# One order of work for every batch tile, and a fourth table read whole, in a recommendation tower

### What is the reference?

```python
# ids: 2048 x 32; tables of 64 floats a row: 3 of 125000 rows, 6 of 12500, 11 of 1250, 12 of 1000
e = jnp.stack([tbl_0[ids[:, 0]], ..., tbl_31[ids[:, 31]]], axis=1)   # 2048 x 32 x 64
s = jnp.sum(e, axis=-1)                                              # 2048 x 32
z = s[:, ROW] * s[:, COL]                                            # all 496 pairs of fields
h = jnp.concatenate([z, dense_ctx], axis=1)                          # 2048 x 512
h = jnp.maximum(h @ W_top1 + b_top1, 0.0)                            # 512 x 512
h = jnp.maximum(h @ W_top2 + b_top2, 0.0)                            # 512 x 256
y = h @ W_top3                                                       # 256 x 1
```

### What was edited?

A fourth table is scanned, from tile 5 on; gathers fall from 12 to 10 in each of tiles 5, 6 and 7 (114 to 108). All steps run in one order. From step 2 on the other fields' sums stand behind the third layer, without filler matmuls; the scan look-up stands ahead of the wait for h1. From step 3 on VectorE weighs h2 ahead of the scans and the gather sum of the same step. PLAN says how many scan pieces VectorE reduces at four places of a step: ahead of the scan picks, ahead of the gather sum, behind its split, and at the end.

```diff
-SCANNED = GATHERED[:-4:-1]
-FIRST_TILE = [2, 3, 4]
+SCANNED = GATHERED[:-5:-1]
+FIRST_TILE = [2, 3, 4, 5]
-PLAN = [(0, 7, 2, 0), (3, 2, 2, 2), (4, 3, 2, 0)]
+PLAN = [(0, 7, 2, 0), (2, 7, 2, 1), (2, 2, 2, 0), (2, 4, 2, 1)]
...
-        def ps_first(t, n):
-            if t <= EARLY:
-                return (ps_h1[0][:, 0:TB], ps_h1[1][:, 0:TB], ps_h2[:, 0:TB], ps_s[:, TB:2 * TB])[n]
-            return ps_h1[n // 2][:, n % 2 * TB:(n % 2 + 1) * TB]
+        def ps_first(n):
+            return (ps_h1[0], ps_h1[1], ps_h2, ps_s)[n][:, n // 3 * TB:(n // 3 + 1) * TB]
... ScalarE
-            for t in range(EARLY):
+            for t in range(TILES - 2):
...
-            for t in range(EARLY, TILES - 2):
-                first_units(t, 0)
-                if t > EARLY:
-                    copy_results(t - 1, t)
-                first_units(t, 1)
-                copy_sums(2 * t + 3, small_sums)
-                copy_right(t + 1, 0)
-                copy_sums(2 * t + 4, other_sums)
-                second_units(t, 0)
-                copy_right(t + 1, 1)
-                second_units(t, 1)
... VectorE
-            for t in range(EARLY):
-                onehot_at, gather_at, split_at, end_at = PLAN[t]
+            for t in range(TILES - 2):
+                onehot_at, gather_at, split_at, end_at = PLAN[t] if t < len(PLAN) else (0, 0, 0, 0)
                 build_onehot(t + 2)
                 if SCANS[t + 1]:
                     build_scan_onehot(t + 1)
...
                 pick_rows(t + 2, 2)
+                if t >= EARLY:
+                    weigh_units(t)
                 sum_pieces(gather_at)
                 sum_gathered(t + 1, 0)
                 split_gathered(t + 1)
                 sum_pieces(split_at)
                 multiply_pairs(t + 1, 1)
                 sum_pieces(end_at)
-            for t in range(EARLY, TILES - 2):
-                build_onehot(t + 2)
-                if t > EARLY:
-                    weigh_units(t - 1)
-                build_scan_onehot(t + 1)
-                pick_scan_rows(t + 1)
-                sum_gathered(t + 1, 0)
-                split_gathered(t + 1)
...
-            weigh_units(t - 2)
             build_scan_onehot(t)
+            pick_scan_rows(t)
             clear_gathered(t)
             sum_gathered(t, 0)
             split_chunk(0)
-            pick_scan_rows(t)
... TensorE (first_layer and second_layer go; step takes their place in every step)
-            def early_step(t):
+            def step(t):
+                look_up_scanned(t + 1)
                 pe.wait_ge(h1_ready, (t + 1) * KT)
-                look_up_scanned(t + 1)
                 sums_of_small(t + 1)
...
                 first_layer_part(t + 1, 0, (0, 1))
                 first_layer_part(t + 1, 1, (0, 1))
-                third_layer_units(t)
-                pe.wait_ge(y_copied, t + 1)
-                first_layer_part(t + 1, 2, (0, 1))
-                keep_busy(ps_s[:, 0:TB], sel_pair[:, 0, 0, :], sums_t[:, :], 30 if t == 0 else 10)
-                sums_of_others(t + 1)
-                pair_factors(t + 1, 1)
+                if t < EARLY:
+                    third_layer_units(t)
+                else:
+                    third_layer(t)
+                if t < EARLY - 1:
+                    pe.wait_ge(y_copied, t + 1)
+                    first_layer_part(t + 1, 2, (0, 1))
+                    keep_busy(ps_s[:, 0:TB], sel_pair[:, 0, 0, :], sums_t[:, :], 30 if t == 0 else 10)
+                    sums_of_others(t + 1)
+                    pair_factors(t + 1, 1)
+                else:
+                    sums_of_others(t + 1)
+                    pe.wait_ge(y_copied, t + 1)
+                    first_layer_part(t + 1, 2, (0,))
+                    pair_factors(t + 1, 1)
+                    first_layer_part(t + 1, 2, (1,))
                 first_layer_part(t + 1, 3, (0, 1))
                 pe.wait_ge(z_ready, t * 3 + 6)
...
-            first_layer(t - 1)
+            look_up_scanned(t)
+            pe.wait_ge(h1_ready, t * KT)
             sums_of_small(t)
             sums_of_others_chunk(0)
```

More of the change, by code:

```diff
@@ L486, in first_units @@
                 for k in (2 * i, 2 * i + 1):
-                    act.activation(h1[:, k, :], ps_first(t, k), ACT.Relu, bias=b1_sb[:, k:k + 1]
+                    act.activation(h1[:, k, :], ps_first(k), ACT.Relu, bias=b1_sb[:, k:k + 1]
                                    ).then_inc(h1_ready, 1)
@@ L558, in _ @@
             first_units(t - 1, 0)
-            copy_results(t - 2, t - 1)
             first_units(t - 1, 1)
@@ L910, in first_layer_part @@
                 for k in ks:
-                    last = pe.matmul(ps_first(t, n), W1_sb[:, k, n * P:(n + 1) * P], z[:, t % 2, k, :],
+                    last = pe.matmul(ps_first(n), W1_sb[:, k, n * P:(n + 1) * P], z[:, t % 2, k, :],
                                      start=(k == 0), stop=(k == KT - 1))
@@ L969, in early_step @@
                 first_layer_part(t + 1, 3, (2, 3)).then_inc(h1_in_psum, 1)
[L971 to L985, removed]
             def spread_blocks(q):
@@ L1066, in _ @@
             first_layer_part(0, 3, (2, 3)).then_inc(h1_in_psum, 1)
[L1067 to L1072, removed]
+            for t in range(TILES - 2):
+                step(t)
             t, b = LAST, 1
```

### Where does the old version spend its time?

The page is one execution under the profiler, slowest core; times in us unless marked ns, Lnnn a source line. Parts: engine busy times, 40 slices in busy tenths (PEclk is TensorE's granted clock), DMA queues, the critical chain, the costliest instruction groups (busy, mean ns, idle before and its releaser), DMA issues.

```text
span 178.1 us, 2670 instructions
## 1 busy us (share of the span) xinstructions
PE 147.6 (83%) x999; PEld 109.2 (61%) x999; DVE 111.4 (63%) x201; ACT 57.6 (32%) x120; POOL 116.9 (66%) x118
## 2 busy tenths in 40 slices
PE   0844399997985879858488888999999899999795
PEld 0411277765754657536365566787687578779683
DVE  3799995866885968079979376763782476214000
ACT  3799602033200233121221223321422332151452
POOL 1777777778777777777777787787777777600000
PEclk9999999999999999999999999999999999999999
DMA  5999999999999999999994108620301111100000
GB/s 182 342 376 385 375 379 384 315 342 345 378 385 376 373 318 371 376 350 330 313 316 104 22 22 294 195 56 22 102 18 25 30 29 26 28 1 0 0 4 0
DMA packets 18945, 36.94 MB, mean 207 GB/s; under 512 B 4916, under 2 KB 8276, under 8 KB 18932
## 3 DMA queue, kind: packets, MB, share of 16 engines
q1 hardware_dynamic: 14960, 32.90, 53.8%
q0 software_dynamic: 3648, 3.74, 7.8%
q10 hardware_dynamic: 324, 0.12, 0.4%
HBM read 36.58 MB, written 0.17 MB: 206 GB/s over the span
## 4 chain that ended last, share of the span: by engine, by line
POOL 59%; issue 18%; PE 17%; DMA 3%; ACT 2%; DVE 1%
POOL gathered L452 59%; PE ps_h1a L1098 3%; PE ps_h L936 2%; PE ps_h1b L911 2%; PE ps_s L936 2%; PE ps_h1a L911 2%; DMA index<-in_ids_rows 2%; DMA gathered<-in_tbl,index 1%; PE ps_h L1107 1%; PE ps_s L1107 1%; PE ps_look L1098 1%; ACT h L546 1%; PE ps_look L859 1%; DVE gather_parts L644 1%; PE ps_h1b L1098 1%
## 5 line engine op out<-in xcount | busy, mean ns | idle before, releaser
L452 POOL DMA_INDIRECT gathered<-in_tbl,index x114 | 116.7, 1024 | 37.8 <-issue 34.5
L618 DVE SCALAR_TENSOR_TENSOR picked<-row_all,ids_sb,ps_look 128x512 bf16<-128x512 uint8 x24 | 17.2, 742 | 8.9 <-PE ps_look L844 7.2
L677 DVE TENSOR_REDUCE scan_parts<-rows 128x11 f32<-128x704 f32 x27 | 22.2, 876 | 0.0
L911 PE MATMUL ps_h1a<-z,W_sb 128*128 128x256 f32 x80 | 19.5, 385 | 1.9 <-DVE z L671 1.6
L911 PE MATMUL ps_h1b<-z,W_sb 128*128 128x256 f32 x80 | 19.6, 379 | 0.0
L911 PEld LDWEIGHTS ps_h1a<-z,W_sb 128*128 128x128 f32 x80 | 14.8, 190 | 5.5 <-DVE z L671 2.8
L739 DVE TENSOR_REDUCE sum_parts<-rows 128x8 f32<-128x512 f32 (+1 forms) x23 | 16.1, 742 | 1.4 <-DMA rows<-in_small_tables 1.2
L477 ACT ACTIVATE sums_t<-ps_s 96x256 bf16<-96x256 f32 (+2 forms) x17 | 6.2, 364 | 32.1 <-PE ps_s L879 17.4
L911 PEld LDWEIGHTS ps_h1b<-z,W_sb 128*128 128x128 f32 x80 | 15.0, 190 | 1.9
L644 DVE TENSOR_REDUCE gather_parts<-gathered 128x12 f32<-128x768 f32 (+4 forms) x9 | 8.9, 992 | 11.0 <-DMA gathered<-in_tbl,index 11.0
L844 PE MATMUL ps_look<-onehot,sum_parts 128*32 128x256 bf16 x192 | 9.1, 287 | 7.3 <-ACT onehot L467 4.3
(11 more groups left out here) (116 smaller groups left out, 209.8 us busy)
## 6 DMA issues: line engine op xcount, KB each, us to landing
block_all<-blocks_dram SPq DMA_DIRECT2D x14, 768.0 KB, 11.7
rows<-in_scan_tables SPq DMA_DIRECT2D x27, 352.0 KB, 13.7
rows<-in_small_tables SPq DMA_DIRECT2D x11, 320.0 KB, 6.3
rows<-in_small_tables SPq DMA_DIRECT2D x12, 256.0 KB, 7.2
gathered<-in_tbl,index POOLq DMA_INDIRECT x114, 2.4
row_all<-row_dram SPq DMA_DIRECT2D x28, 48.0 KB, 10.5
W_sb<-in_W SPq DMA_DIRECT2D x4, 256.0 KB, 11.1
keys_all<-keys_dram SPq DMA_DIRECT2D x4, 192.0 KB, 4.2
```

What stands on the lines that cost most here:

```text
L452: pool.indirect_dma_start(gathered[:, b, n, :], None, tables[GATHERED[f]], bass.IndirectOffsetOnAxis(index[:, t * TILE_CHUNKS + c, f:f + 1 ...
L618: dve.scalar_tensor_tensor(picked[:, b, 2 * i:2 * i + 2, :].rearrange("p q n -> p (q n)"), row_all[:, b, 2 * i:2 * i + 2, :].rearrange("p ...
L677: dve.tensor_reduce(scan_parts[:, s, first:first + PIECE_ROWS], scan_rows[s % 2][:, k * PIECE_ROWS * DIM:(k + 1) * PIECE_ROWS * DIM].rearr ...
L911: last = pe.matmul(ps_first(t, n), W1_sb[:, k, n * P:(n + 1) * P], z[:, t % 2, k, :], start=(k == 0), stop=(k == KT - 1))
```

### How fast was the old version?

| what | value |
|---|---|
| median of 3 runs | 180.78 us |
| profiled execution: time, span | 179.94 us, 178.1 us |
| TensorE (PE) busy | 147.6 us, 83% |
| VectorE (DVE) busy | 111.4 us, 63% |
| ScalarE (ACT) busy | 57.6 us, 32% |
| GpSimd (POOL) busy | 116.9 us, 66% |
| granted TensorE clock | 1.00 |
| chain that ended last: POOL gathers, issue, PE | 59%, 18%, 17% |

### Faster or slower?

The edit cost 2.4% of the run time.

The kernel after takes 185.28 us (median of 4 runs, 184.76 to 185.72) against 180.88 us for the kernel before (its three runs above and one more, 180.34 to 181.43): ratio 1.0242, 95% interval 1.0200 to 1.0284. The profiled execution took 185.12 us with a span of 183.3 us, where it was 178.1 us before.

What follows compares the result with a forecast made beforehand. From tile 3 on TensorE was taken as the limit, GpSimd a near second. Terms -4.2 (entry) + 5.4 (step 3) + 0.6 (steps 4 and 5) + 1.0 (end) = +2.8 us; predicted 183.4 us, range 180.0 to 186.5.

Steps and rivals of the forecast that it cites:

- Step 3: Tile 4's look-up to the next sums_of_small: four scan reductions precede the gather sum; 22.0 us against 16.64, 5.4 us lost.
- The entry: Up to tile 4's look-up: no fillers, sums issued sooner, look-up ahead of h1 wait; 103.3 instead of 107.46, gaining 4.2 us.
- Steps 4 and 5: h2, weigh, gather sum, copy, pairs and z in one chain: 16.2 us each against 15.43 and 16.34, 0.6 us lost.
- The end: End of kernel: the first half's gather sum now follows the scan picks, about 1.0 us lost.
- The gathers saved: Six gathers fewer, about 7.5 us of GpSimd, buy little since TensorE's order already hid most of them.
- The strongest other side: New order's waits are half as long, entry gain stays: near 179.0 us; chance of faster by over 0.3%: 0.15.

### Why the forecast of slower was right, and where its sum was off

Forecast: 183.4 us, slower. Measured: 185.28 us against 180.88, ratio 1.0242. The direction and the place were right; the sum was +2.8 us where +4.4 was measured (+5.2 between the two profiled spans). One term carries most of the miss. (Added to the 180.78 us that stood as the time before, +2.8 gives 183.6 us; the 0.2 us down to 183.4 has no term.)

Some words first. Step 2 and step 3 are those that run the layers of tile 2 and tile 3. The gather sum is VectorE's sum of the gathered table rows of the next tile; h2 is the output of the second layer, which VectorE weighs with the weights of the third; z is the product of the pairs of fields, here its half that needs the gathers; the look-up is TensorE's of the scanned tables. sums_of_small, the matmuls for the small fields' sums, comes once a step, and its start serves as a mark.

**The main cause** is the fourth scanned table, and in it VectorE's reductions in step 3. With the new order kept and the fourth table taken out (and the reductions placed as before) the kernel took 179.14 us, ratio 0.9881 to before: the order is a gain of about 1%, and the table a loss of about 6 us on top. With the nine reductions of that table, all in step 3, cut to an eighth of their data the time fell from 185.28 to 181.76 us, more than half of that loss. With all reductions kept, but four of them taken from between the weighing of h2 and the gather sum and put into the step before, it was 182.63 us. In the kernel after these four hold up the sum of a gather that has landed already, TensorE stands idle for 3.74 us behind it, and the step takes 20.87 us from mark to mark; with the four moved the wait is 0.57 us and the step 17.21. Of the some 2.6 us that are left of the table's price, the profiled executions put 1.63 ahead of tile 4's mark (the late gathers of step 2 and the clock behind them) and 0.9 in step 3.

**Step 3 would take 22.0 us from look-up to the next sums_of_small, with TensorE idle some 4 us.** Right: 21.97 us and 3.74 us. The chain was read from rows before the change: h2, weighing, 0.82 us a reduction, gather sum. That it fits to 0.03 us is in part luck. TensorE's granted clock fell to its lower level behind the wait, which the forecast did not have in it; with filler matmuls in that wait the clock stayed at 1.00 and the step was 0.49 us shorter. It was no more, as the next look-up then waited 0.63 us for VectorE's one-hots.

**The entry would gain 4.2 us, with the look-up of tile 4 at 103.3.** This is the step that failed, a mis-sized term: the look-up came at 105.89, a gain of 1.6 us, and 2.6 us were missing. The gather sum started at 96.62 us, where before it started at 95.68: VectorE had fewer reductions ahead of it and waited 3.50 us for the gathers. That is 0.9 us of the 2.6. TensorE waited in one stretch of 2.91 us, and its granted clock was 0.50 between 100 and 102 us, where the forecast had priced the matmuls at full speed. From the gather's matmul to the look-up took 7.64 us, and 6.32 us with fillers in the wait: 1.3 us more. The last 0.4 us lie in the forecast's own estimate of that chain. The kernel before had its own fillers and short waits in this place, and in its profiled execution the clock was 1.00 throughout. With three tables TensorE's longest wait in this step comes earlier and is 1.95 us, the clock stays at 1.00 behind it, and sums_of_small of tile 4 starts at 105.36 instead of 106.99.

**Steps 4 and 5 would take 16.2 us each and lose 0.6 us together.** Right: 16.27 us each, 0.77 us lost. It is the new order's chain and hardly the table: with three tables the steps took 16.19 and 16.12 us.

**The end would lose 1.0 us.** It lost 0.67 us, with the first half's gather sum behind the scan picks, as said. With three tables it is the same, 22.91 against 22.90 us from the last mark to the end.

**The gathers saved would buy little.** Right: GpSimd ended its last gather at 150.0 instead of 154.9 us (4.9 us sooner, where 7.5 was forecast), and the end came 5.2 us later. From tile 4 on the gathers had landed when VectorE came to sum them.

**The strongest other side, waits half as long as forecast and 179.0 us,** did not come about: TensorE's wait in step 3 was 3.74 us of the 4 forecast, and the entry's gain did not stay. A time like it came only without the fourth table.

What remains open is the landing of the gathers in step 2. With the fourth table's loads cut to an eighth, the kernel with the short reductions took 181.69 instead of 181.76 us, so cutting that load saves no time. But in its trace, of an unusually long execution, the DMA engines were still full from 93 to 97 us, where in the kernel before their share had fallen to 0.61 at 93, so whether full DMA engines delay the gathers is not shown. Against three tables the kernel after is 1.63 us behind at tile 4's mark: 0.44 us of it is the gather's matmul (98.25 against 97.81), the rest the time from there to the mark, at the lower clock. Whether the fourth table pays in the old order is open too; its runs spread from 181.57 to 185.53 us.

### What carries over to other kernels?

Work moved from one engine to another is paid where it is put. Nine reductions of 0.88 us stood in a step in which TensorE waits for VectorE, and shortening them to 0.24 us gave 3.5 us back. Put such work into a wait of its own engine, and ahead of an operand that has not landed rather than of one that has: moving four of them in this way gave 2.65 us. When a change bundles an order with a trade of work, time the two apart; here one was a gain of 1.2% and the bundle a loss of 2.4%.

### What did the runs show of the hardware?

- A wait of 2.91 us was followed by 0.50 of the clock between 100 and 102 us, and one of 3.74 us by 0.55 between 120 and 122; with the waits filled by small matmuls the clock was 1.00 in both places. The length of a single wait does not decide it: the three-table kernel, with 1.95 us as its longest wait in that step, and the kernel after, with one of 1.84 us at 79 us, kept 1.00 behind these, while the kernel with the fillers fell to 0.55 between 80 and 82 us behind one of 1.12 us.
- The same loss of clock cost 1.32 us in one step and 0.49 us in the next, where VectorE's one-hots, 0.63 us after TensorE's last matmul ahead of them, set the following start.
- The granted clock differs between executions of one kernel and goes with the time. Of 13 executions of the kernel before that were timed beside the first experiments, four had a mean of 0.972 and a median of 181.9 us, and six had 0.99 or more and a median of 180.8 us. The 1.00 of its profile belongs to one execution.
- The reduction of 11 sums from 704 floats a partition takes 0.88 us and that from 88 takes 0.24 us. The Trainium skill, page "VectorE: DVE Perf Modes", section "The perf-mode tier table (the rule you actually need)", has this operation run at the 1× rate only, and its section "Specifications" gives a clock of 0.96 GHz. By these two an estimate for 616 floats more, at one a cycle, is 0.64 us; the rows agree, with 0.64 us.
